# Attention of one core: query loads in two parts, row copies inside the step, and relative-value jobs between score products

### Which function is being tuned?

```python
idx = jnp.clip(pos[None, :] - pos[:, None], -MAX_REL, MAX_REL) + MAX_REL
rk2 = rel_k[idx]
rv2 = rel_v[idx]
attn1 = jnp.einsum('bhqd,bhkd->bhqk', q, k)
attn2 = jnp.einsum('bhqd,qkd->bhqk', q, rk2)
attn = jax.nn.softmax((attn1 + attn2) / scale, axis=-1)
w1 = jnp.einsum('bhqk,bhkd->bhqd', attn, v)
w2 = jnp.einsum('bhqk,qkd->bhqd', attn, rv2)
x = (w1 + w2).transpose(0, 2, 1, 3).reshape(B, S, E)
```

### What was edited?

The query load of chunks 0 and 1 becomes two: chunk 0 is issued after the band load for chunk 2, chunk 1 stays where it was, with a semaphore of its own. ScalarE takes the row copies of a step's first two jobs ahead of its first and second exponential, the others after both, as before. The 12 jobs "w" and "t" alternate with first-pass products instead of standing in a row, the relative-key rows of chunk 2 are spread anew behind them, and chunk 0 takes key tiles 8 and 9 ahead of tile 0.

```diff
-        ORDER = [[5, 6, 7, 0, 8, 1, 9, 2, 10, 3, 11, 4, 12, 13, 14, 15],
+        ORDER = [[5, 6, 7, 8, 9, 0, 10, 1, 11, 2, 12, 3, 13, 4, 14, 15],
...
-        JB0 = spread(m1, r2, K1 + 2, 7)
-        JB = m1[:K1] + JWT + JB0[K1:]
+        JB0 = spread(m1, r2, K1 + 12, 6)
+        JB = m1[:K1] + [j for two in zip(JWT, m1[K1:]) for j in two] + JB0[K1 + len(JWT):]
...
-                load_q(go, 0, 2, s_q)
+                load_q(go, 1, 2, s_q1)
                 load_k(go, 1, 0, 2 * CH, s_k)
...
+            load_q((0, 0), 0, 1, s_q)
             load_ahead((0, 0), None)
...
                 load_near((g, 0), 2, ((g, 0), 1))
+                load_q((g, 1), 0, 1, s_q)
                 rows((g, 0), 2)
                 load_near((g, 0), 3, ((g, 0), 2))
                 load_ahead((g, 1), (g, 0))
...
-                    loaded = {r2[0]: s_qmid, r3[0]: s_qlast}.get(job)
+                    loaded = {r1[0]: s_q1, r2[0]: s_qmid, r3[0]: s_qlast}.get(job)
...
+                    cuts = (0, 0, 0, len(jobs)) if i == 0 else (0, 1, 2, len(jobs))
                     for pair in range(2):
+                        take_rows(go, jobs[cuts[pair]:cuts[pair + 1]])
                         act.wait_ge(s_st, val(go, NST, 2 * n + pair + 1))
...
-                    take_rows(go, jobs)
+                    take_rows(go, jobs[cuts[2]:])
```

More of the change, by code:

```diff
@@ L470, in attention @@
         ops = ctx.enter_context(nc.psum_tensor("o_ps", [P, CH], F32))
-        (s_q, s_k, s_v, s_qmid, s_kmid, s_qlast, s_kend, s_knear, s_krest, s_vnear, s_vrest, s_ones, s_job, s_taken, s_mc, s_mready,
+        (s_q, s_q1, s_k, s_v, s_qmid, s_kmid, s_qlast, s_kend, s_knear, s_krest, s_vnear, s_vrest, s_ones, s_job, s_taken, s_mc, s_mready,
          s_row, s_st, s_exp, s_pv, s_pw, s_oc, s_rcp, s_out, s_pwz, s_seen, s_copied, s_less, s_held,
          s_turned, s_summed) = [sem(n) for n in (
-             "q_loaded", "k_loaded", "v_loaded", "q_mid_loaded", "k_mid_loaded", "q_last_loaded", "k_end_loaded", "k_near_loaded", "k_rest_loaded",
+             "q_loaded", "q_next_loaded", "k_loaded", "v_loaded", "q_mid_loaded", "k_mid_loaded", "q_last_loaded", "k_end_loaded", "k_near_loaded", "k_rest_loaded",
              "v_near_loaded", "v_rest_loaded", "ones_ready", "job_done", "job_taken", "max_chain", "max_split",
@@ L700, in store @@
             def store(go):
-                sp.wait_ge(s_taken, val(go, NJ, NJ + (AT_B + K1 if go[1] == 0 else AT_A) + len(JWT)))
+                sp.wait_ge(s_taken, val(go, NJ, NJ + (AT_B + JB.index(JWT[-1]) + 1 if go[1] == 0 else AT_A + len(JWT))))
                 dst = (t["att"][go[1]] if isinstance(go[0], int) else
@@ L999, in _ @@
                 chunk((g, 0), 3)
-                pool.wait_ge(s_job, val((g, 1), NJ, AT_B + K1 + NW))
+                pool.wait_ge(s_job, val((g, 1), NJ, AT_B + JB.index(JWT[NW - 1]) + 1))
                 pool.sem_inc(s_seen, 1)
```

### What did one profiled run look like?

How to read it: one execution, slowest core, us unless ns; L and a number is a source line. 1 busy time by engine, 2 the same in 40 slices (tenths; PEclk the granted TensorE clock), 3 DMA queues, 4 the chain that set the end, 5 groups by cost and what they waited for, 6 DMA issues and landing times. The chain is left out here.

```text
span 2949.9 us, 54906 instructions
## 1 busy us (share of the span) xinstructions
PE 2504.8 (85%) x17240; PEld 1169.4 (40%) x17240; DVE 1808.6 (61%) x4873; ACT 1316.5 (45%) x1541; POOL 486.3 (16%) x892
## 2 busy tenths in 40 slices
PE   4818989897987989898799889887989948998998
PEld 2502333433433343333334334432433345665666
DVE  4828767766776777677667767776777351333123
ACT  2512545454554545454454446454545712323222
POOL 1540111111111211111111112111111221001000
PEclk9956989998998999899999989998999979999999
DMA  5992132323423341333334133313332024002000
GB/s 164 284 203 64 48 63 72 76 53 68 100 62 63 73 82 47 62 91 67 71 70 87 47 63 75 77 47 62 94 72 55 10 70 114 8 8 72 8 8 15
DMA packets 390838, 212.23 MB, mean 72 GB/s; under 512 B 178551, under 2 KB 379771, under 8 KB 390523
## 3 DMA queue, kind: packets, MB, share of 16 engines
q1 hardware_dynamic: 299162, 167.31, 25.2%
q10 hardware_dynamic: 91360, 41.05, 5.1%
HBM read 124.83 MB, written 83.02 MB: 70 GB/s over the span
## 5 line engine op out<-in xcount | busy, mean ns | idle before, releaser
L1030 DVE TENSOR_REDUCE mx<-sc_ps 128x1 f32<-128x512 f32 (+5 forms) x2368 | 1261.8, 570 | 563.6 <-PE sc_ps L808 549.4
L933 ACT ACTIVATE pr<-st_ps 128x1024 f32<-128x1024 f32 x1024 | 1003.0, 1022 | 984.1 <-PE st_ps L828 472.8
L808 PE MATMUL sc_ps<-ks,qs 96*128 96x512 bf16 (+3 forms) x2432 | 731.2, 366 | 112.7 <-ACT band_rows L913 76.2
L828 PE MATMUL st_ps<-qs,ks 99*128 99x512 bf16 (+3 forms) x2304 | 624.3, 351 | 19.2 <-issue 17.0
L854 PE MATMUL o_ps<-pr,vs 128*32 128x512 f32 (+4 forms) x5120 | 574.2, 540 | 0.4 <-ACT pr L933 0.4
L982 POOL COPY pw<-pr 32x128 f32<-32x128 f32 (+3 forms) x752 | 230.0, 306 | 1403.8 <-ACT pr L933 1308.3
L808 PEld LDWEIGHTS sc_ps<-ks,qs 96*128 96x128 bf16 x2432 | 194.7, 98 | 654.1 <-DVE mx L1030 245.1
L828 PEld LDWEIGHTS st_ps<-qs,ks 99*128 99x128 bf16 x2304 | 218.0, 101 | 214.2 <-ACT pr L933 57.1
L1419 PE MATMUL hp_ps<-x1t,w1s 128*128 128x512 f32 x512 | 231.3, 605 | 21.0 <-ACT hid L1495 16.9
L1433 PE MATMUL op_ps<-w2s,hid 128*128 128x256 f32 x960 | 212.5, 383 | 0.0
L1495 ACT ACTIVATE hid<-hp_ps,b1s 128x512 f32<-128x512 f32 x128 | 86.1, 686 | 273.2 <-PE hp_ps L1419 273.0
(11 more groups left out here) (148 smaller groups left out, 1407.6 us busy)
## 6 DMA issues: line engine op xcount, KB each, us to landing
near<-skewed_rows SPq DMA_DIRECT2D x32, 1280.0 KB, 7.5
skewed_rows<-band_rows ACTq DMA_DIRECT2D x98, 220.5 KB, 2.7
skewed_rows<-band_rows ACTq DMA_DIRECT2D x117, 147.0 KB, 2.1
k_parts<-parts SPq DMA_DIRECT2D x64, 192.0 KB, 3.4
ks<-k_parts SPq DMA_DIRECT2D x144, 64.0 KB, 2.2
ks<-k_parts SPq DMA_DIRECT2D x48, 192.0 KB, 7.0
v_ones<-vst SPq DMA_DIRECT2D x64, 136.0 KB, 2.3
near<-side_rows SPq DMA_DIRECT2D x32, 256.0 KB, 8.1
```

What stands on the lines that cost most here:

```text
L808: mm = pe.matmul(bank[:, a - lo:e - lo], qs[0:KR, qc, h, q0:q0 + P], ks[0:KR, kind, h, a:e], start=(i == 0), stop=True, skip_group_check=True)
L828: mm = pe.matmul(st[:, h, a - CH * qc:e - CH * qc], ks[:, kind, h, P * kt:P * kt + P], qs[:, qc, h, a - CH * qc:e - CH * qc], start=(i == ...
L933: act.activation(pr[:, n % PRB, 2 * pair:2 * pair + 2, :], st[:, 2 * pair:2 * pair + 2, :], ACT.Exp).then_inc(s_exp, 1)
L1030: ins = dve.tensor_reduce(mx[:, row, place:place + 1], bank[:, a:e], AX.X, ALU.max)
```

### How fast was the old version?

| | before |
|---|---|
| median of three runs | 2980.06 us |
| profiled execution, its own time | 2951.67 us |
| span of its profile | 2949.9 us |
| TensorE matmul busy | 2504.8 us (85%) |
| VectorE busy | 1808.6 us (61%) |
| ScalarE busy | 1316.5 us (45%) |
| in the attention stage (218 to 2352 us): TensorE / VectorE / ScalarE busy | 1875.00 / 1506.92 / 1089.06 us |

### What happened to the run time?

Run time went down by 6.6%.

| | before | after |
|---|---|---|
| median of four runs each | 2975.39 us (2953.74 to 2992.53) | 2777.46 us (2773.03 to 2784.72) |
| span of the profile | 2949.9 us | 2778.7 us |
| TensorE matmul busy | 2504.8 us (85%) | 2477.2 us (89%) |
| VectorE busy | 1808.6 us (61%) | 1797.3 us (65%) |
| ScalarE busy | 1316.5 us (45%) | 1319.8 us (47%) |

The ratio is 0.9341, with a 95% interval of 0.9274 to 0.9408: 198 us of the medians. The two profiles differ by 171.2 us. The kernel before scatters by 1.3% from run to run and its profiled execution (2951.67 us) lies at the low end; in later comparisons its median was 2959.82 and 2962.54 us. So some 13 to 24 us of the 198 may rest on that scatter.

What follows compares the result with a forecast made beforehand. The prediction took TensorE to set the attention stage's pace; 89 + 45 + 10 - 25, about 120 us, took 2980 to 2860 us, between 2815 and 2910, with a 0.84 chance of faster by over 2%.

Steps and rivals of the forecast that it cites:

- The main cause: Attention stage: TensorE sets the pace, what it waits for can be won, while VectorE and ScalarE have slack.
- The query term: Group boundaries: with the load issued during chunk 1 the query wait vanishes; seven times (10.7 + 2) make 89 us.
- half to two thirds: Row copies ahead of exponentials in a step's first two places: share of waits won, about 35 us, plus 10 us slow clock.
- The 25 us taken off: Deduction for early copies with a DMA issue holding ScalarE ahead of exponentials, and for new waits for VectorE's row maxima.
- the late key load: Slower case: query wait becomes key-load wait and some 90 copies delay exponentials 0.7 us each; about 3040 us; over 2% slower: 0.03.
- the 10 us: Interleaved jobs: spare TensorE the 11.9 us wait for turned outputs; counted as 10 us because VectorE's work there stays the same.

### Why was the prediction right in direction and too small?

The prediction was 2860 us, about 120 us of gain, from four terms: 89 us for the query load, 45 us for the row copies (35 us of waits and 10 us of slow clock), 10 us for the interleaved jobs, and 25 us taken off for new waits. The kernel took 2777.46 us, a ratio of 0.9341, some 196 of the 2975 us before. Added one after the other, the parts measured 93 us (load alone, ratio 0.9688), 78 us more (load and copies, 0.9426) and 25 us more (all three, 0.9341; by the medians this last step is 14 us).

**The main cause was named rightly.** TensorE set the pace of the attention stage, and its waits for two other engines went: 76.3 us for the query rows and 71.3 us for ScalarE's row copies, of 171.2 us between the two profiles; 27.6 us more came from the same matmuls, which took less time at a mean granted clock of 0.954 instead of 0.934. The query term was right in size: with the split load alone the kernel took 2871.29 us, 93 us by the ratio, where the prediction had 89.

**The step that failed most is the size of the row copies, "half to two thirds" of their waits, 35 us, and 10 us for the clock.** With the early copies alone the kernel took 2866.1 us, ratio 0.9692, 92 us; on top of the split load they gave 78 us, and as the last of the three parts, when the new places of the jobs had already taken some of the same waits, between 46 (medians) and 65 us (ratios). Both halves of the term were too small. Of the waits, 39.4 us in five of the eight groups became 1.2; that is an estimated 61 us in eight, where the prediction had 35. And TensorE's busy time fell in five groups by 14.7 us with the copies alone (1175.02 to 1160.36 us) and by 28.4 us on top of the split load (1183.63 to 1155.19 us), where the prediction had 10 for the whole kernel.

The prediction gave the first two places of a step half to two thirds of the waits; they had nearly all. Only 35 of 130 copies in five groups made TensorE wait, and 20 of them, four a group, made 34.4 of the 39.4 us, in waits of 1.64 to 1.77 us; these were the copies of a step's first job. The third job behind such a row product writes its bank again, still ahead of the step's value products, while the copy stood behind two exponentials of 1.02 us each. For a row product in the second place the value products come first, and the wait is short, 0.23 or some 0.52 us, as here in the kernel before:

```profile
430.26 0.31 PE L747 MATMUL sc_ps<-line,qs 96*128 96x166 bf16 x2
...
431.62 1.07 PE L854 MATMUL o_ps<-pr,vs 128*32 128x320 f32 x16
432.92 0.61 PE L808 MATMUL sc_ps<-ks,qs 96*128 96x512 bf16 x3 [0.23 <-ACT band_rows L913]
```

The 1.2 us that stay are five waits of 0.25 us in the first step of a chunk, where the copies still stand behind both exponentials. The size should have been all of the waits that the two places caused, and the slow matmuls behind them.

**The 25 us taken off did not come.** The prediction said that part of the saved time would turn into waits for VectorE's row maxima and that copies ahead of an exponential would hold TensorE up. The waits for row maxima were 22.1 us before and 21.9 after, with a new row of 1.6. The early copies do delay exponentials, by more than the prediction counted: it took one DMA issue of 0.50 us beside each copy, and there are two, of 0.38 and 0.50 us. ScalarE's wait for these issues ahead of exponentials, in five groups after, reads

```profile
ACT pr L937 <- issue: 31.7, 25, 1.7
...
PE st_ps L830 <- ACT pr L937: 3.2, 6, 0.8
...
PE st_ps L828 <- ACT pr L937: 1.1, 4, 0.4
```

but TensorE felt 4.3 us of the 31.7. ScalarE had slack (684.33 us busy of 1236.3), and a value product needs the exponential of the step before, not of its own. The fear that the query wait would become one for the late key load is answered too: no such wait stands among TensorE's rows after the change.

**The jobs alone were worth more than 10 us, by something that the prediction did not look at.** Alone they took the kernel to 2920.26 us, ratio 0.9874, 37 us. Their waits behind the turned outputs fell only from 16.6 to 12.3 us in five groups: four waits of 0.4 to 0.9 us a group instead of one of 2.0 and some of 1.0; that VectorE still does the same work there is the likely reason. But the same edit moves the relative-key rows of chunk 2 to other places of their steps; with that line alone the kernel took 2941.73 us, ratio 0.994, and the waits for row copies fell from 39.4 to 27.8 us in five groups, as much as with all new places. So parts two and three overlap, and on top of the others the new places gave 14 us by the medians, 25 by the ratios, instead of 37. There five groups became 8.3 us shorter, of which 6.7 us are the waits behind the turned outputs (18.9 to 12.2 us), so for these waits the 10 us were a fair size. The interleaving and the order of key tiles were not separated.

**What stays open.** The wait for query rows was 53.6 us in five groups before, but 44.6 with the early copies and 44.1 with the new places, though neither touches that load, and 51.0 with only the relative-key rows of chunk 2 moved. The difference lies behind the start of the load: at each of the five boundaries of all four kernels TensorE begins to wait 1.0 to 2.8 us ahead of the first of its six transfers. With the early copies alone the six took 2.85 us to issue at all five boundaries, before 2.85 to 4.19 us. Why some of these issues took longer, no run tells. And 24 us of the 198 lie between the profiled execution of the kernel before (2951.67 us) and its median; no profile shows them.

### What carries over to other kernels?

When an engine waits for the release of a ring buffer, find which places in the step have too few jobs between write and reuse, and count all waits of these places as won if the release moves ahead of the long instructions, with the matmuls that run slower behind them: here moving a 0.46 us copy ahead of two 1.02 us exponentials took away 38.2 of 39.4 us. Do not take off a lump for waits that might come on engines with slack; name the row that would grow, and check whether the consumer needs it that soon. When an edit moves jobs, look at where every kind of job lands in its step, not only the kind that the edit is about.

### What did the runs show of the hardware?

A short wait does not always cost the same. TensorE waited 1.64 us for a row copy in the kernel before and 1.63 us in the run with the new places alone, with the same matmuls ahead of it and behind it. Before:

```profile
1224.39 0.39 PE L808 MATMUL sc_ps<-ks,qs 96*128 96x512 bf16 x1 [1.64 <-ACT band_rows L913]
...
1228.63 0.39 PE L808 MATMUL sc_ps<-ks,qs 96*128 96x512 bf16 x1
```

With the new places alone:

```profile
1209.29 0.39 PE L808 MATMUL sc_ps<-ks,qs 96*128 96x512 bf16 x1 [1.63 <-ACT band_rows L913]
...
1211.95 0.39 PE L808 MATMUL sc_ps<-ks,qs 96*128 96x512 bf16 x1
```

From the first of these products to the second took 4.24 us in one and 2.66 us in the other. The windows behind the two waits (us; busy time of TensorE, its weight loads, VectorE, ScalarE and GpSimd; granted clock, DMA share, GB/s), before:

```profile
1224.40:1228.00 3.60, 3.60 (x23) 1.39 (x24) 1.46 (x3) 0.00 (x0) 0.00 (x0) 0.54 0.17 48
```

With the new places alone:

```profile
1209.30:1213.00 3.70, 3.70 (x48) 2.06 (x48) 2.60 (x4) 0.78 (x1) 0.00 (x0) 1.00 0.17 46
```

Once the granted clock was 0.54 and 23 matmuls got done, once 1.00 and 48. A clock of 0.5 is the lower of the two levels, 1.2 of 2.4 GHz. The Trainium skill, page "TensorE: Matmul & The Clock Gate", section "What's actually happening", says that these two are the states of the clock gate and that activity releases the higher one; the trace agrees on the two levels, with 0.54 in one window and 1.00 in the other. So a wait of the same length cost 1.58 us more in one case than in the other; what decided between them, no run shows.

When one wait is taken away, the clock can still fall behind another. In the profile with the split load alone the 53.6 us of waiting were gone from five groups, yet the groups were only 41.3 us shorter, and TensorE's busy time was 1183.63 us instead of 1175.02, at 0.95 in both. This is one pair of executions, and that of the kernel before was one of its shorter ones; over the whole span the granted clock was 0.918 to 0.935 in seven runs of the kernel before and 0.939 to 0.944 in the four with the split load. In the profiles the clock of the five groups rose to 0.98 only when a second part went with the load (busy 1155.19 us with the early copies, 1152.04 us with the new places). For example, in the run with the split load alone the clock fell behind waits that were left, two of 0.98 us for the turned outputs ahead of the second of these windows and one of 1.72 us for a row copy ahead of the fourth:

```profile
1034.00:1037.00 3.00, 1.28 (x7) 0.53 (x7) 2.75 (x7) 1.96 (x3) 0.00 (x0) 1.00 1.03 122
1037.30:1041.00 3.70, 3.70 (x17) 1.15 (x17) 2.07 (x4) 0.04 (x1) 0.00 (x0) 0.56 1.09 242
1043.00:1047.00 4.00, 2.72 (x18) 0.81 (x10) 2.99 (x5) 2.44 (x4) 1.56 (x5) 1.00 0.00 0
1047.40:1051.00 3.60, 3.56 (x21) 1.05 (x22) 1.20 (x2) 0.00 (x0) 0.00 (x0) 0.53 0.25 69
```
